# Another order for the set-up of an attention kernel, with more of the row maxima in it and the late weights behind the maximum rows

### What does this kernel compute?

```python
x = x + xattn(layernorm(x), ctx, mask)   # 16 heads of 16, 4096 context rows
x = x + attn(layernorm(x))               # recurrent state with a gate per step and head
x = x + ffn(layernorm(x))                # 8 experts, top 2, and a shared one

def cross_attention(query, context, mask, Wq, bq, Wkv, bkv, Wout, bout, num_heads):
    q = query @ Wq + bq
    kv = context @ Wkv + bkv
    ...
    scores = jnp.einsum('bhid,bhjd->bhij', q, k) * scale
    scores = jnp.where(mask[:, None, None, :], -jnp.inf, scores)
    attn = jax.nn.softmax(scores, axis=-1)
    out = jnp.einsum('bhij,bhjd->bhid', attn, v)
    ...
    return out @ Wout + bout
```

### What was edited?

`SPLIT_PASSES` runs all high by high passes first, then those with the low weights, then those with the low context, and the wait for the low context moves in front of these. The high parts of chunk c + 2 are made at the end of round c. Keys of chunks 6 and 7 are both projected in round 6. Chunk 0 is loaded before the weights and chunk 1 behind them, the warming matmuls at the start go from 16 to 36, and both slots are set to one ahead of the inverse root. The ones and the mask in the third slot come by a copy from the first slot. 43 of the 171 events come before the loop, where it was 38. `max_rows(0)` is issued ahead of the first fill of pair 2, `max_rows(6)` ahead of the late weights, and the two largest late weights behind `max_rows(7)`.

```diff
@@ -44,7 +44,7 @@
 HPB = 4
 
 
-SPLIT_PASSES = [(w, t, c) for c in range(NC) for w, t in ((0, 0), (0, 1), (1, 0))]
+SPLIT_PASSES = [(w, t, c) for w, t in ((0, 0), (1, 0), (0, 1)) for c in range(NC)]
 
 
 PIECES = [(0, 0, 2), (1, 0, 2), (0, 2, 4), (1, 2, 4), (0, 4, 6), (1, 4, 6), (0, 6, 7), (0, 7, 8), (1, 6, 8)]
@@ -70,9 +70,9 @@
 
 MAXIMA = maximum_events()
 
-EARLY = {(3, 0): 2, (3, 1): 2, (4, 0): 2, (4, 1): 2, (5, "keys"): 2, (5, 0): 2, (5, 1): 2, (6, "keys"): 2, (6, 0): 2, (6, 1): 2,
-         (7, "keys"): 2, (7, 0): 2, (7, 1): 2, (8, 0): 2, (8, 1): 2, (9, 0): 3, (9, 1): 3}
-AHEAD = 2
+EARLY = {(3, 0): 2, (3, 1): 2, (4, "keys"): 2, (4, 0): 2, (4, 1): 2, (5, "keys"): 2, (5, 0): 2, (5, 1): 2, (6, "keys"): 3, (6, 0): 2, (6, 1): 2,
+         (7, 0): 3, (7, 1): 3, (8, 0): 2, (8, 1): 3, (9, 0): 3, (9, 1): 2}
+AHEAD = 4
 BEFORE_LOOP = sum(EARLY.values()) + AHEAD
 DOUBLES = STEPS // 2
 HALF_PAIR = STEPS_A_PAIR // 2
@@ -104,10 +104,17 @@
         FIRST_OF[_n] = SOURCE[_e[1], _e[2]]
 BEFORE = [max([m for m in range(n) if (EVENTS[m][0] == "both") == (e[0] == "both")], default=-1) for n, e in enumerate(EVENTS)]
 
-HIGH_BEFORE = {0: 2, 2: 3, 3: 4, 4: 5, 5: 6, 6: 7}
+HIGH_BEHIND = {0: 2, 1: 3, 2: 4, 3: 5, 4: 6, 5: 7}
 LOWS_BY_DVE = 3
 
-WARM = {"start": 16, "rows": 2, "on": 11, "ln2": 19, "copy": 3, "qv": 8, "ln3": 14}
+
+def keys_at(c):
+
+    return range(c, c + 1) if c < NCH - 2 else range(c, NCH) if c == NCH - 2 else range(0)
+
+
+
+WARM = {"start": 36, "rows": 2, "on": 11, "ln2": 19, "copy": 3, "qv": 8, "ln3": 14}
 
 def build(nc, x, ctxT_in, mask, carry_in, Wq, Wkv, Wout, bias_cols, rows_all, AqT, AkT, AvT, AoT, gateT, guT, downT, out):
     with ExitStack() as top:
@@ -285,6 +292,15 @@
                     sp.dma_start(kslot[s][ROWS * g:ROWS * g + 1, :].bitcast(F32).rearrange("o (c k) -> o c k", k=P),
                                  mrow[:, :].bitcast(F32)).then_inc(sem(f"mask_row{s}"), 16)
 
+            def third_slot_rows():
+                sp.wait_ge(sem("v_proj"), 2 * (PARTS + 1))
+                sp.wait_ge(sem("ctx_lows_pool"), NCH - LOWS_BY_DVE)
+                for s in range(2):
+                    sp.wait_ge(sem(f"mask_row{s}"), 32)
+                for g in range(2):
+                    rows = slice(ROWS * g, ROWS * g + PART0)
+                    sp.dma_start(kslot[2][rows, :].bitcast(F32), kslot[0][rows, :].bitcast(F32)).then_inc(sem("mask_row2"), 16)
+
             def max_rows(p):
                 sp.wait_ge(sem("mt_ready"), p + 1)
                 for g in range(2):
@@ -292,13 +308,14 @@
                         sp.dma_start(qall[ROWS * g + 1 + j:ROWS * g + 2 + j, p, :].bitcast(F32).rearrange("o (q t) -> o q t", t=NQ),
                                      mt[:, p % 2, j, g, :].bitcast(F32)).then_inc(sem(f"max_rows{p % 2}"), 16)
 
+            load_chunk(0)
             sp.dma_start(wkv_sb[:, :, 0:D], wkv_v[:, :, 0:D]).then_inc(sem("wk_loaded"), 16)
-            load_chunk(0)
             sp.dma_start(x_sb[:, :, :], x.rearrange("(q p) d -> p q d", p=P)).then_inc(sem("x_loaded"), 16)
+            sp.wait_ge(sem("wk_loaded"), 16)
             load_chunk(1)
             sp.dma_start(wkv_sb[:, :, D:2 * D], wkv_v[:, :, D:2 * D]).then_inc(sem("wv_loaded"), 16)
+            sp.dma_start(mask_u8[:, :], mask.rearrange("(c k) -> c k", k=P)).then_inc(sem("mask_loaded"), 16)
             load_chunk(2)
-            sp.dma_start(mask_u8[:, :], mask.rearrange("(c k) -> c k", k=P)).then_inc(sem("mask_loaded"), 16)
             load_chunk(3)
             sp.dma_start(bc[:, :], rows_all.partition_broadcast(P)).then_inc(sem("bc_loaded"), 16)
             sp.dma_start(carry[:, :], carry_in).then_inc(sem("bc_loaded"), 16)
@@ -306,19 +323,18 @@
             sp.wait_ge(sem("mask_ready"), 1)
             mask_row(0)
             mask_row(1)
+            load_chunk(5)
             piece(0)
             piece(1)
-            load_chunk(5)
+            load_chunk(6)
             sp.dma_start(wout_sb[:, :, :], Wout.rearrange("(c p) n -> p c n", p=P)).then_inc(sem("wout_loaded"), 16)
             piece(2)
-            load_chunk(6)
-            piece(3)
             load_chunk(7)
-            for i in range(4, len(PIECES)):
+            for i in range(3, len(PIECES)):
                 piece(i)
-            mask_row(2)
+            third_slot_rows()
+            max_rows(0)
             fill(2, 0)
-            max_rows(0)
             fill(2, 1)
             max_rows(1)
             fill(3, 0)
@@ -335,19 +351,20 @@
             fill(7, 0)
             max_rows(5)
             fill(7, 1)
+            max_rows(6)
             for s in range(SLOTS):
                 for half in range(2):
                     sp.wait_ge(sem(f"filled{s}{half}"), FILLED * 2)
-            late_loads = [(aqT, AqT), (akT, AkT), (avT, AvT), (aoT, AoT), (gT, gateT), (gu, guT)]
+            late_loads = [(aqT, AqT), (akT, AkT), (avT, AvT), (aoT, AoT), (gT, gateT)]
             for dst, src in late_loads:
                 sp.dma_start(dst[:, :, :], src.rearrange("(c p) n -> p c n", p=P)).then_inc(sem("late_loaded"), 16)
-            sp.dma_start(wd[:, :, :], downT.rearrange("e f d -> f e d")).then_inc(sem("late_loaded"), 16)
             sp.wait_ge(sem("ao_padded"), 1)
             for hh in range(HPB):
                 sp.dma_start(ao_pad[32 * hh:32 * hh + HD, :, :],
                              AoT.rearrange("(a h e) o -> h e a o", h=HPB, e=HD)[hh]).then_inc(sem("late_loaded"), 16)
-            max_rows(6)
             max_rows(7)
+            sp.dma_start(gu[:, :, :], guT.rearrange("(c p) n -> p c n", p=P)).then_inc(sem("late_loaded"), 16)
+            sp.dma_start(wd[:, :, :], downT.rearrange("e f d -> f e d")).then_inc(sem("late_loaded"), 16)
             sp.wait_ge(sem("late_loaded"), LATE)
             sp.wait_ge(sem("out_ready"), 1)
             sp.dma_start(out, out_sb[:, :]).then_inc(sem("out_stored"), 16)
@@ -371,10 +388,9 @@
                 pool.wait_ge(sem(name + "_var"), 1)
                 pool.tensor_tensor(rstd[:, 0:n], veps[:, 0:n], mhalf[:, 0:n], ALU.pow).then_inc(sem(name + "_root"), 1)
 
-            pool.memset(kslot[0][:, :].bitcast(F32), 1.0).then_inc(sem("slot_ones"), 1)
+            for s in range(2):
+                pool.memset(kslot[s][:, :].bitcast(F32), 1.0).then_inc(sem("slot_ones"), 1)
             inverse_root("ln1", NQ)
-            pool.wait_ge(sem("ln1_root"), 1)
-            pool.memset(kslot[1][:, :].bitcast(F32), 1.0).then_inc(sem("slot_ones"), 1)
 
             def split_low(c):
                 pool.wait_ge(sem("ctx_highs"), c + 1)
@@ -383,12 +399,10 @@
 
             for c in range(LOWS_BY_DVE, NCH):
                 split_low(c)
-                if c == LOWS_BY_DVE:
-                    pool.wait_ge(sem("qn_turned"), 1)
+                if c == LOWS_BY_DVE + 1:
+                    pool.wait_ge(sem("wkv_low"), 2)
+                    pool.wait_ge(sem("qn_turned"), 4)
                     pool.memset(vall[:, :, :, HD], 1.0).then_inc(sem("v_ones"), 1)
-            pool.wait_ge(sem("v_proj"), 2 * (PARTS + 1))
-            pool.wait_ge(sem("ctx_lows_pool"), NCH - LOWS_BY_DVE)
-            pool.memset(kslot[2][:, :].bitcast(F32), 1.0).then_inc(sem("slot_ones"), 1)
 
             def constants():
                 made = sem("made")
@@ -441,14 +455,18 @@
                 return (ctx_high[c % PARTS], ctx_low[c % PARTS])
 
             def project_keys(c):
-                if c < LOWS_BY_DVE:
-                    pe.wait_ge(sem("ctx_lows"), c + 1)
-                else:
-                    pe.wait_ge(sem("ctx_lows_pool"), c - LOWS_BY_DVE + 1)
+                pe.wait_ge(sem("ctx_highs"), c + 1)
                 for g in range(NC):
                     if c:
                         pe.wait_ge(sem("k_low"), 2 * c - 1 + g)
                     for n, (wi, ti, dc) in enumerate(SPLIT_PASSES):
+                        if (wi, g, n) == (1, 0, NC):
+                            pe.wait_ge(sem("wkv_low"), 1)
+                        if (ti, g, n) == (1, 0, 2 * NC):
+                            if c < LOWS_BY_DVE:
+                                pe.wait_ge(sem("ctx_lows"), c + 1)
+                            else:
+                                pe.wait_ge(sem("ctx_lows_pool"), c - LOWS_BY_DVE + 1)
                         m = pe.matmul(ps[:, 2 + g, :], wkv[wi][:, dc, g * P:(g + 1) * P], passes_of(c)[ti][:, dc, :],
                                       start=n == 0, stop=n == len(SPLIT_PASSES) - 1)
                     m.then_inc(sem("k_proj"), 1)
@@ -555,11 +573,12 @@
 
             pe.wait_ge(sem("ident_ready"), 1)
             keep_warm(WARM["start"], 7)
-            pe.wait_ge(sem("wkv_low"), 1)
+            pe.wait_ge(sem("wkv_high"), 1)
             made = 0
             for c in range(NCH + LAG):
-                if c < NCH:
-                    project_keys(c)
+                for k in keys_at(c):
+                    project_keys(k)
+                if keys_at(c):
                     for _ in range(EARLY.get((c, "keys"), 0)):
```

(31 more changed lines are left out.)

### What did one profiled run look like?

One profiled execution on the slowest core, in us unless ns is written; L12 is line 12 of the kernel. 1 busy time (PEld: TensorE's weight loads), 2 busy tenths in 40 slices (PEclk: granted clock), 3 DMA queues, 4 the chain that ended last, 5 costly groups with the idle time before them and its releaser, 6 DMA issues.

```text
span 354.1 us, 5853 instructions; the slowest of 8 cores (344.2 to 354.1 us)
## 1 busy us (share of the span) xinstructions
PE 295.6 (83%) x2403; PEld 180.9 (51%) x2403; DVE 214.3 (61%) x325; ACT 177.9 (50%) x230; POOL 37.3 (11%) x39
## 2 busy tenths in 40 slices
PE   6569788999829988888988889984698999989996
PEld 2357566666615544444444445542354445646654
DVE  0665155777747887868858888884384004366341
ACT  2335344342206775857657776763466992370132
POOL 7410322251000000000000000260000000000000
PEclk9669899999976999999989999998598999995899
DMA  6721434211524640551720943589000000000000
GB/s 149 239 75 53 134 99 109 77 37 48 101 47 57 89 90 3 92 88 38 117 27 11 154 76 48 102 231 289 7 0 2 2 3 0 0 2 0 1 2 15
DMA packets 16122, 24.02 MB, mean 68 GB/s; under 512 B 7616, under 2 KB 11648, under 8 KB 14688
## 3 DMA queue, kind: packets, MB, share of 16 engines
q1 hardware_dynamic: 15680, 23.39, 30.6%
q10 hardware_dynamic: 416, 0.26, 0.4%
HBM read 10.79 MB, written 0.13 MB: 31 GB/s over the span
## 4 chain that ended last, share of the span: by engine, by line
PE 54%; DVE 13%; issue 13%; DMA 6%; POOL 6%; ACT 4%; SPq 4%; POOLq 0%; ACTq 0%
PE ps L528 15%; PE ps L513 10%; PE ps L470 9%; PE ps L452 7%; DVE pm L952 6%; PE ps L464 4%; DVE pm L955 3%; POOL ctx_low L381 3%; DMA ctx_raw<-in_ctxT 3%; PE ps L715 2%; DMA qall<-mt 2%; PE ps L432 2%; ACT ctx_high L748 2%; SPq L347 2%; ACT pT L817 1%
## 5 line engine op out<-in xcount | busy, mean ns | idle before, releaser
L817 ACT ACTIVATE pT<-ps 128x1024 f32<-128x1024 f32 x128 | 124.0, 1024 | 65.8 <-PE ps L513 65.6
L952 DVE TENSOR_REDUCE pm<-ps 128x2 f32<-128x1024 f32 x85 | 104.0, 1223 | 36.9 <-PE ps L470 36.4
L470 PE MATMUL ps<-kslot,qall 64*128 64x512 f32 x256 | 70.8, 453 | 18.7 <-DVE pm L952 13.0
L513 PE MATMUL ps<-qall,kslot 64*128 64x256 f32 x512 | 66.2, 322 | 13.2 <-DMA qall<-mt 12.3
L528 PE MATMUL ps<-pT,vall 128*17 128x256 f32 x1024 | 71.2, 398 | 0.0
L513 PEld LDWEIGHTS ps<-qall,kslot 64*128 64x128 f32 x512 | 48.0, 197 | 45.3 <-issue 21.1
L955 DVE TENSOR_REDUCE pm<-ps 128x1 f32<-128x512 f32 x86 | 58.8, 684 | 9.6 <-PE ps L470 9.6
L470 PEld LDWEIGHTS ps<-kslot,qall 64*128 64x128 f32 x256 | 34.3, 200 | 32.2 <-DVE pm L952 10.1
L528 PEld LDWEIGHTS ps<-pT,vall 128*17 128x17 f32 x1024 | 24.1, 99 | 28.5 <-issue 11.3
L452 PE MATMUL ps<-ctx_high,wkv_high 128*128 128x512 f32 x32 | 15.8, 494 | 14.1 <-POOL ctx_low L381 5.5
L765 ACT ACTIVATE kp<-ps,cols 128x512 fp32r<-128x512 f32 x16 | 11.0, 689 | 28.1 <-PE ps L452 28.1
(11 more groups left out here) (188 smaller groups left out, 269.8 us busy)
## 6 DMA issues: line engine op xcount, KB each, us to landing
kslot<-kp SPq DMA_DIRECT2D x72, 128.0 KB, 4.4
ctx_raw<-in_ctxT SPq DMA_DIRECT2D x8, 512.0 KB, 5.8
kslot<-kp SPq DMA_DIRECT2D x42, 64.0 KB, 2.5
gu<-in_guT SPq DMA_DIRECT2D x1, 2304.0 KB, 13.6
wd<-in_downT SPq DMA_DIRECT2D x1, 1152.0 KB, 16.2
wkv_sb<-in_Wkv SPq DMA_DIRECT2D x2, 256.0 KB, 7.0
qall<-mt SPq DMA_DIRECT2D x32, 1.0 KB, 2.0
bc<-in_rows SPq DMA_DIRECT2D x1, 416.0 KB, 5.7
```

Source lines behind the costliest of these rows:

```text
L470: return pe.matmul(ps[:, bank, :], qall[rows, p, qt::NQ], kslot[p % SLOTS][rows, kc * CH:(kc + 1) * CH], start=True, stop=True)
L513: m = pe.matmul(ps[:, 2 * (s % 2) + g, j * T:(j + 1) * T], kslot[p % SLOTS][rows, kt * P:(kt + 1) * P], qall[rows, p, :], start=True, stop ...
L817: act.activation(pT[s % 4][:, :, :], ps[:, 2 * (s % 2):2 * (s % 2) + 2, :].rearrange("p a (j t) -> p (a j) t", j=2), ACT.Exp, scale=SCALE) ...
L952: dve.tensor_reduce(pm[:, p % 2, :, qt, kc], ps[:, 4:6, :], AX.X, ALU.max).then_inc(sem("ring_read"), 1)
```

### How long did it take before?

| | |
|---|---|
| median of 3 timed runs | 356.26 us (355.26 to 365.65) |
| time of the profiled execution | 355.99 us |
| its span on the slowest core | 354.1 us |
| spans of the eight cores | 344.2 to 354.1 us |
| TensorE, VectorE, ScalarE, GpSimd busy | 295.6, 214.3, 177.9, 37.3 us |
| maximum of two blocks on VectorE (L952) | 85 times, 1223 ns each |
| maximum of one block on VectorE (L955) | 86 times, 684 ns each |
| key rows into a slot, 128 KB each | 72 transfers, 4.4 us from issue to landing |
| maximum rows into `qall`, 1 KB each | 32 transfers, 2.0 us from issue to landing |

### What was expected?

TensorE was taken to bound the set-up and to alternate with VectorE in the loop, with waits for maximum rows. Terms -8.5 -4.5 -7.2 -3 +5 gave -18, from 356.3 to about 338 us, range 331 to 347.

### What happened to the run time?

New time over old: 0.957, so faster.

| | before | after |
|---|---|---|
| median | 355.76 us | 340.53 us (338.13 to 342.05, 4 runs) |
| ratio to before | | 0.957, 95% interval 0.952 to 0.963 |
| span of the profiled execution, slowest core | 354.1 us | 338.4 us |
| spans of the eight cores | 344.2 to 354.1 us | 331.2 to 338.4 us |

The kernel became 15.2 us (4.3%) faster; 338 had been forecast. The experiments further down add lines to it.

What follows compares the result with a forecast made beforehand.

Steps and rivals of the forecast that it cites:

- Maximum rows of pair 6 ahead of the late weights: Loop: rows 6 no longer queue behind late weights, so one 7.2 us wait of the scores should go.
- Front of the set-up: Set-up start: no 3.4 us wait for kp, first two key rounds at high clock, slightly earlier start; gain 8.5 us.
- High parts of the context a round earlier and the passes with its low parts last: Set-up key projection: most of TensorE's 5.5 us waits for GpSimd's low parts should go; gain 4.5 us.
- Five maxima out of the loop: Loop: 5.0 us of VectorE work leaves, worth perhaps 3 us because TensorE shares the limit.
- The wait for pair 2's key rows: Loop start: event 42 needs key rows issued behind maximum rows 0; scores about 9 us behind them, loss 5 us.
- The other side that was feared: Set-up: VectorE's packed maxima and GpSimd's memsets cancel two gains, stall 12 us, about 358 us; no separate chance given.

Runs made afterwards that it cites:

- its middle alone: Kernel before with only high parts a round earlier, low-context passes and their wait last, chunks 5 to 7 loaded a place earlier: 349.6 us, ratio 0.984.

### Why the forecast came out near, and which of its steps did not

The forecast was 338 us against the measured 340.5, a sum of five gains and losses. Each is held here against the runs that set it apart.

**The main cause.** Most of the 15.2 us came from the maximum rows of pair 6, which no longer queue behind the late weights: with the order of the late loads alone the old kernel took 344.8 us instead of 355.5, and with nothing but those rows moved 346.5 instead of 355.75. The set-up adds little on balance. The maximum rows of pair 0 go out 11.2 us earlier, and 7.5 of those are spent again, because a maximum of pair 2 now stands ahead of the first scores and its key rows are issued behind those maximum rows.

**Maximum rows of pair 6 ahead of the late weights, forecast as a gain of 7.2 us, the length of TensorE's wait for them.** Right mechanism, too small: 10.7 us were measured with this part alone (8.6 to 11.6 by its interval). The wait cost more than its idle time, since the 5.7 us behind it ran at a granted clock of 0.56, and the time between the weighted sums of two pairs that holds the wait fell from 31.0 to 22.2 us, by 8.8. What held the rows was the weights: a small load behind them took 3.84 us to issue, and rows of 1 KB took 5.76 us to land where 2.0 is the median. Without the two big weights ahead of them, four such loads were issued in 1.86 us.

**Front of the set-up (first chunk loaded first, more warming, the memsets and the first keys' low parts moved forward), forecast as a gain of 8.5 us: one wait of 3.4 us, the low clock of the first two key rounds and a slightly earlier start.** Too large: put into the old kernel alone it took 350.2 us against 355.5, a gain of 5.3 (3.3 to 6.6 by its interval). The forecast took the wait and the clock from the slowest core, whose wait was 3.4 us and whose granted clock was 0.67 in both stretches from 10 to 30 us. Over the eight cores that wait was 1.7 to 3.7, and of the other seven one had 0.71 in the second stretch, five 0.83 and one 1.00. On the core that was read, the first value projection does start 8.5 us earlier with the front alone (34.03 and 25.49); in the median of the cores it is 6.1. Of the 6.1, 5.2 were left where the maximum rows of pair 0 are issued: behind the first wait for low parts the low clock had come back on five of the cores, granted 0.66 or 0.83 from 30 to 40 us, and these issue the rows at 94.3 to 95.0 us, the three others at 91.2 to 93.0. With the whole change, where that wait is gone, all eight cores have 1.00 in that stretch. That fits, but no run takes the wait away with the front in place and nothing else.

**High parts of the context a round earlier and the passes with its low parts last, forecast as a gain of 4.5 us.** Held: put into the old kernel alone, with the last three chunks loaded a place earlier, it took 349.6 us against 355.75, a gain of 6.1 (2.6 to 8.7 by its interval), and the waits for low parts, 5.5 us before, are gone from the trace.

**Five maxima out of the loop, forecast as a gain of 3 us.** Held, a little small: the loop of the changed kernel took 173.9 us, and 178.3 with 38 maxima ahead of it instead of 43. In the time of the kernel it was 4.3 us, between the changed kernel with the key rows of pair 2 there in time (333.6 us) and the one with 38 maxima (337.9).

**The wait for pair 2's key rows, forecast as a loss of 5 us.** Right that it comes and swallows what the extra maxima would fill, but too small: taking it away, by issuing the first key rows of pair 2 ahead of the maximum rows of pair 0, made the changed kernel 7.0 us faster, 333.6 instead of 340.5. Scores were to start 9 us behind the issue of the maximum rows; it was 11.4 on the slowest core (89.34 to 100.73). The last of the six key transfers landed 4.5 us behind the end of its issue and not the 2 to 3 that were estimated; counted from the start of its issue it was 5.09, and the profile's median for such a transfer was 4.4. It also left TensorE idle for 7.7 us, and at a granted 0.50 in the 10 us that followed. As made, the extra maxima cost 2.7 us, where the forecast's two terms (a gain of 3, a loss of 5) come to 2: with 38 maxima ahead of the loop, as before, the kernel takes 337.9.

**The sum.** Minus 18 was forecast and minus 15.2 measured. That it came so near is in part luck: three terms were mis-sized, the front by 3.2 us too much, the rows of pair 6 by 3.5 too little, the key rows' wait by 2.0 too little, and these misses partly cancel. The parts measured one by one (10.7, 5.3 and 6.1, less the 2.7) add up to 19.4, so about 4 us are lost where they meet. About 1 of these is in the set-up: the changed kernel with 38 maxima ahead of the loop has the maximum rows of pair 0 out 11.0 us earlier, where its front and its middle alone give 5.2 and 6.9, together 12.1. Another 2.4 is in the loop of that kernel, 178.3 us against 175.9 with the late order alone; 2.0 of it are in the first pair. From 10 to 15 us behind the first exponential, five of its eight cores ran at a granted 0.55 to 0.84; with the late order alone every core had 1.00 there. Why the clock stays low longer is open, as is the rest, which is no more than the intervals of the parts. Keys of the last two chunks in one round, the copy into the third slot and the later wait for the low weights ran only in the whole change, so what each is worth is not shown.

**The other side that was feared**, 358 us because VectorE, with more maxima in a shorter set-up, would swallow its gains, did not come: the maximum rows of pair 0 went out 11.2 us earlier, and with pair 2's first key rows issued ahead of them TensorE waited for VectorE 3.9 us in all between 80 and 110.

### What carries over to other kernels?

A transfer of 1 KB that an engine waits for belongs ahead of megabytes in the same queue, and the gain can be more than the wait that the trace shows: here 10.7 us against 7.2, since TensorE came out of the wait at the lower clock. When work is moved ahead of a fixed point, look up what its first item reads: one maximum of pair 2, moved ahead of the first scores, cost 7 us until its key rows were issued ahead too. Size a gain on several cores, not on the slowest alone: here its low clock promised 8.5 us at the first values, and the median of the cores gave 6.1.

### What was not expected of the hardware?

Issuing itself stalled behind large transfers: a small load that SyncE issues in 0.42 to 0.46 us with no big weight ahead of it took 3.84 us behind 3.4 MB in one kernel and 8.45 us in another, so everything behind it in SyncE's order was late as well.

A small operation of VectorE was held by a memset of GpSimd. In the kernel before, its timeline has
```profile
15.54 3.51 POOL L377 MEMSET kslot<- 128x4096 f32 x1
15.71 0.16 DVE L893 TENSOR_TENSOR newt<-newt,veps 128x2 f32<-128x2 f32 x1
15.90 3.17 DVE L895 TENSOR_SCALAR newt<-newt 128x2 f32<-128x2 f32 x1
```
and after, with the memset done before:
```profile
17.15 0.17 DVE L913 TENSOR_SCALAR newt<-newt 128x2 f32<-128x2 f32 x1
```
The same two elements per partition took 3.17 us and ended with the memset (2.12 to 3.17 over the eight cores, each time to the memset's end), and take 0.17 without it; the TENSOR_TENSOR during the memset was not held. The Trainium skill ("SBUF — State Buffer", Who interferes with whom) names `tensor_scalar` among the operations that can take the port pair shared with GpSimd, and says of VectorE in the modes that do so "Whoever issues first gets the shared pair for the whole instruction". The trace agrees: the memset had started 0.36 us earlier. The first keys' low parts, which stood behind this operation, are part of what the new front moves.
